# Convolutional attention block: turned maxima sent from GpSimd's queue, image work of a chunk moved ahead, first two chunks interleaved

## The edit

GpSimd issues the store of the turned maxima in place of ScalarE, in the same slot. The squares, high parts and sums of a chunk get slots of their own, up to 28 slots ahead of the chunk's begin; the image load moves with them. The fold is normalised two slots later, and one more position of a chunk turns the maxima in slot 4 instead of 3. In the prologue VectorE makes the sums and low image parts of chunks 0 and 1 that GpSimd made, the work of the two chunks is interleaved, the statistics of chunk 2 use another bank, and its matmuls, scalings and residues stand between the first maxima.

```diff
+def image_slots(g):
+    if g == LEAD or g % CHUNKS == 0:
+        return -5, (0, 1, 2), (3, 4, 5), 0, 3
+    if g % CHUNKS == 1:
+        return -15, (-13, -9, -8), (-2, 0, 1), -4, 3
+    return -28, (-22, -21, -17), (-10, -8, -7), -4, 3
+IMAGE_LOAD = at_slots(lambda load, squares, highs, sums, lows: (load,))
...
+LOWS = at_slots(lambda load, squares, highs, sums, lows: (lows,))
...
-    return 4 if any(q in (17, 25) for _, q in active((n - 1) * KT + 3)) else 3
+    return 4 if any(q in (1, 17, 25) for _, q in active((n - 1) * KT + 3)) else 3
...
-                for g, at in BEGIN.items():
-                    if slot == at - 5:
-                        load_image(g)
+                if slot in IMAGE_LOAD:
+                    load_image(IMAGE_LOAD[slot][0])
...
             queries_keys(0, (1,))
             stats(1, pro_stat)
-            rest_and_values(0)
+            rest(0)
 
             pe.wait_ge(wprep_out, 2)
             queries_keys(1)
             spread_rstd(1, pro_rstd)
-            rest_and_values(1)
-            queries_keys(2)
-            spread_rstd(2, pro_rstd)
+            all_values(0)
+            rest(1)
+            all_values(1)
             pe.wait_ge(identb_made, 1)
             for n in range(AHEAD):
                 pe.wait_ge(qk_in[n], 96)
...
                     if (n, i) == (0, 2):
-                        qkv_rest(2)
-                        turn_rstd(2)
+                        stats(2, pro_rstd)
+                    if (n, i) == (0, 3):
+                        queries_keys(2, (0,))
+                    if (n, i) == (0, 5):
+                        spread_rstd(2, pro_rstd)
+                    if (n, i) == (0, 6):
+                        queries_keys(2, (1,))
+                    if (n, i) == (1, 0):
+                        rest(2)
...
-            store_c(0)
             for slot in range(SLOTS):
...
-                if i == turn_at(n + 1) + 1 and n + 1 < STEPS:
-                    store_c(n + 1)
...
+                if slot in SQUARES:
+                    square(*SQUARES[slot])
+                if slot in HIGHS:
+                    image_high_part(*HIGHS[slot])
...
-                    if q < 3:
-                        square(g, q)
-                    elif q < 6:
-                        image_high_part(g, q - 3)
...
             chunk_sums(dve, 0)
+            image_low_parts(dve, 0)
...
+            chunk_sums(dve, 1)
...
+            image_low_parts(dve, 1)
...
-            scale(2, 0)
-            scale(2, 1)
             for n in range(AHEAD):
...
-                    if (n, i) == (0, 1):
+                    if (n, i) == (0, 3):
+                        inverse_std(2, 0, pro_rstd)
+                    if (n, i) == (0, 4):
+                        for s in range(1, STD_STEPS):
+                            inverse_std(2, s, pro_rstd)
+                    if (n, i) == (0, 6):
+                        scale(2, 0)
+                    if (n, i) == (0, 7):
+                        scale(2, 1)
                         residue(2, 0)
...
+            def store_c(n):
+                pool.wait_ge(ct_ready, n + 1)
+                pool.dma_start(Q6[PROD:PROW, n % RING, :].rearrange("a (k n) -> a k n", k=KT),
+                              cT[:, n % 2, :]).then_inc(c_stored[n % 2], 16)
...
-            image_low_parts(0)
-            pool.wait_ge(pre_step, STD_STEPS)
-            chunk_sums(pool, 1)
-            image_low_parts(1)
-            for t in range(3):
-                low_part(pool, 0, t)
-            pool.wait_ge(pre_step, 2 * STD_STEPS)
+            pool.wait_ge(l_done, 5)
             chunk_sums(pool, 2)
-            image_low_parts(2)
+            image_low_parts(pool, 2)
...
-                    if slot == at:
-                        chunk_sums(pool, g)
-                    if slot == at + 3:
-                        image_low_parts(g)
+                if slot in SUMS:
+                    chunk_sums(pool, SUMS[slot][0])
+                if i == turn_at(n + 1) + 1 and n + 1 < STEPS:
+                    store_c(n + 1)
+                if slot in LOWS:
+                    image_low_parts(pool, LOWS[slot][0])
...
-                    if slot == fold_load(p) + (2 if p % SPLIT == 1 else 5):
+                    if slot == fold_load(p) + (4 if p % SPLIT == 1 else 7):
                         normalise(p)
                         covered(p)
```

More of the change, by code:

```diff
@@ L108, with at_slots @@
 CHUNK_SPAN = 32
+def image_slots(g):
[4 more added lines that the diff above has]
+    return -28, (-22, -21, -17), (-10, -8, -7), -4, 3
+def at_slots(which):
+    return {BEGIN[g] + q: (g, k) for g in BEGIN for k, q in enumerate(which(*image_slots(g)))}
+IMAGE_LOAD = at_slots(lambda load, squares, highs, sums, lows: (load,))
+SQUARES = at_slots(lambda load, squares, highs, sums, lows: squares)
+HIGHS = at_slots(lambda load, squares, highs, sums, lows: highs)
+SUMS = at_slots(lambda load, squares, highs, sums, lows: (sums,))
+LOWS = at_slots(lambda load, squares, highs, sums, lows: (lows,))
 VALUE_SLOTS = (6, 7)
@@ L491, in chunk_sums, with image_low_parts @@
             ch.link(eng.tensor_tensor(sums[0:C, 1, :], sums[0:C, 1, :], squares[0:C, 2, :], ALU.add))
+        def image_low_parts(eng, g):
+            ch = Chain(eng, image_low, 3 * g)
+            for k in range(3):
+                eng.wait_ge(image_high, 3 * g + k + 1)
+                rows, low = (slice(0, P), 2 * k + 1) if k < 2 else (slice(C, 2 * C), 2 * k)
+                ch.link(eng.tensor_tensor(flat_rows(x_split[rows, g % 2, low, :]), block(g, k, rows=rows),
+                                          flat_rows(x_split[rows, g % 2, 2 * k, :]), ALU.subtract))
         def low_part(eng, g, t):
@@ L755, in _ @@
             store_part(1, 2)
-            for n in range(1, AHEAD + 1):
+            for n in range(1, RING):
                 load_qk(n)
@@ L759, in _ @@
                 store_part(2, t)
-            for n in range(AHEAD + 1, RING):
-                load_qk(n)
             for i in range(2):
@@ L925, in stats @@
                 pe.wait_ge(sum_step, 4 * (g + 1))
-                if bank is pro_stat:
+                if g == LEAD - 1:
+                    pe.wait_ge(rstd_done, g)
+                elif bank is pro_stat:
                     need(pe, pre_step, STD_STEPS * (g - 1) + 1)
@@ L1098, in queries_keys, with rest, all_values @@
                         qkv(g, t, i, 0, spread_in_aux=False)
-            def rest_and_values(g):
+            def rest(g):
                 qkv_rest(g)
                 turn_rstd(g)
-                if g + 1 < LEAD and g:
-                    stats(g + 1, pro_stat)
+            def all_values(g):
                 for j in (2, 3, 0, 1):
@@ L1334, in take_rtok @@
                 act.wait_ge(rtok_ready, g + 1)
+                need(act, vt_used, 2 * g)
                 act.activation(rtok[:, :], pair(g)[0][:, P:P + 4], ACT.Copy).then_inc(rtok_done, 1)
@@ L1365, in exps @@
                                ACT.Exp, scale=SCALE).then_inc(exp_done, 1)
[L1367 to L1371, removed]
             def take_o(n):
@@ L1419, in _, with chunk_std @@
                     take_weights(0, 2)
-                    square_mean(0, pro_stat)
-                    log_std(0)
-                    guess_std(0)
-            act.wait_ge(wprep_out, 2)
[L1425 to L1445, removed]
-            store_c(0)
+            def chunk_std(g, bank):
+                square_mean(g, bank)
+                log_std(g)
+                guess_std(g)
+            chunk_std(0, pro_stat)
+            act.wait_ge(wprep_out, 2)
+            take_rstd(0, pro_rstd)
+            high_part(0, 0)
+            high_part(0, 1)
+            chunk_std(1, pro_stat)
+            middle_part(0, 0)
+            middle_part(0, 1)
+            take_rtok(0)
+            high_part(0, 2)
+            middle_part(0, 2)
+            take_rstd(1, pro_rstd)
+            high_part(1, 0)
+            high_part(1, 1)
+            middle_part(1, 0)
+            middle_part(1, 1)
+            for k in range(3):
+                square(2, k)
+            take_v(0, 1)
+            take_v(0, 0)
+            for k in range(3):
+                image_high_part(2, k)
+            take_rtok(1)
+            high_part(1, 2)
+            middle_part(1, 2)
+            take_v(1, 1)
+            take_v(1, 0)
+            chunk_std(2, pro_rstd)
+            take_rstd(2, pro_rstd)
+            high_part(2, 0)
+            high_part(2, 1)
+            middle_part(2, 0)
+            middle_part(2, 1)
+            take_rtok(2)
+            high_part(2, 2)
+            middle_part(2, 2)
             for slot in range(SLOTS):
@@ L1703, in _ @@
                 inverse_std(0, s, pro_stat)
+            chunk_sums(dve, 1)
             dve.wait_ge(spread_in, 16)
             dve.tensor_copy(identb[:, :], ident[:, :]).then_inc(identb_made, 1)
[L1706 to L1721, removed]
-            scale(2, 0)
-            scale(2, 1)
+            scale(0, 0)
+            scale(0, 1)
```

(30 more changed lines are left out.)

## The program it belongs to

```python
# layer 0: three attention layers on unfolded patches, then a convolution
for wr, br, wqkv, we, be in layers:            # 3 layers
    cols = unfold(t)                           # (4, 288, 4096): 32 channels x 3x3 taps, 64x64 pixels
    y = (cols - mean) / sqrt(var + 1e-5) * ln_g + ln_b      # over the 288 rows of a pixel
    q, k, v = split((y.T @ wr.T + br) @ wqkv.T)             # 144 wide each, 8 heads of 18
    # every head: 4 spans of 1024 tokens that attend within themselves
    o = softmax(q @ k.T * 18 ** -0.5) @ v
    t = fold(we @ o + be + cols)               # sums the nine taps back into 32 channels
x = x + (g + elu(conv3x3(t, conv_w, conv_b)))  # g = groupnorm(x)
# layer 1: h = tanh(W1 u + b1); out = sum_j (W2 h + b2)[o, j] * u[j] + bias; u = unfold(groupnorm(x))
x = x + layer1(groupnorm(x))
```

## The kernel as it stood

| | |
|---|---|
| time, median of 3 (lowest to highest) | 1636.54 us (1634.13 to 1706.9) |
| time of the profiled execution | 1635.6 us |
| its span | 1633.8 us (cores: 1624.3 to 1633.8) |
| granted TensorE clock, mean of a core | 0.978 to 0.984 |
| busy: PE, DVE, ACT, POOL | 95%, 77%, 66%, 26% of the span |
| chain that ended last | PE 76%, DVE 11%, DMA 4%, ACT 3% |

### Its profile

How to read it: one execution, slowest core, us unless ns; L and a number is a source line. 1 busy time by engine, 2 the same in 40 slices (tenths; PEclk the granted TensorE clock), 3 DMA queues, 4 the chain that set the end, 5 groups by cost and what they waited for, 6 DMA issues and landing times.

```text
span 1633.8 us, 68666 instructions; the slowest of 8 cores (1624.3 to 1633.8 us)
## 1 busy us (share of the span) xinstructions
PE 1553.2 (95%) x29673; PEld 977.2 (60%) x29673; DVE 1257.6 (77%) x2502; ACT 1086.2 (66%) x2118; POOL 431.5 (26%) x512
## 2 busy tenths in 40 slices
PE   5799999999999999999999999999999999999798
PEld 3546665666566666666566566666656656665265
DVE  4698887888688788788887787887888887884243
ACT  3366776786577777687776676786778776776110
POOL 4421221232324223231332332232223152410000
PEclk9789998999999999999999999999999999999899
DMA  4322123233332233122243342142122244224220
GB/s 136 118 76 60 55 72 109 70 106 93 111 109 87 67 111 102 57 81 63 63 132 82 97 137 82 52 133 81 60 64 83 71 128 126 73 66 84 68 63 6
DMA packets 111716, 140.29 MB, mean 86 GB/s; under 512 B 41750, under 2 KB 73102, under 8 KB 111285
## 3 DMA queue, kind: packets, MB, share of 16 engines
q1 hardware_dynamic: 108469, 134.77, 28.4%
q10 hardware_dynamic: 2944, 1.13, 0.3%
HBM read 102.00 MB, written 33.05 MB: 83 GB/s over the span
## 4 chain that ended last, share of the span: by engine, by line
PE 76%; DVE 11%; DMA 4%; ACT 3%; issue 2%; SPq 2%; POOL 1%; ACTq 1%; POOLq 0%; DVEq 0%
PE score L1039 18%; PE wsum L1053 16%; PE two L1030 16%; DVE mxs L1630 8%; PE aux L975 6%; PE aux L998 5%; PE aux L1019 4%; PE score L1242 3%; DMA Q<-cT 2%; ACT Pt L1364 2%; PE aux L944 1%; PE aux L985 1%; ACTq L1370 1%; DVE cparts L1647 1%; DMA t_pad<-tnew 1%
## 5 line engine op out<-in xcount | busy, mean ns | idle before, releaser
L1630 DVE TENSOR_REDUCE mxs<-two 128x1 f32<-128x512 f32 x1536 | 1015.9, 683 | 230.8 <-PE two L1030 225.3
L1364 ACT ACTIVATE Pt<-score 128x512 f32<-128x512 f32 x1536 | 891.7, 597 | 334.6 <-PE score L1039 317.2
L1039 PE MATMUL score<-Q,K 111*32 111x512 bf16 x6144 | 621.3, 385 | 29.4 <-ACT Pt L1364 17.1
L1030 PE MATMUL two<-K,Q 108*32 108x512 bf16 x6144 | 623.8, 387 | 7.6 <-DVE mxs L1630 6.9
L1053 PE MATMUL wsum<-Pt,Vh 128*32 128x128 f32 x12288 | 587.6, 273 | 0.1
L1053 PEld LDWEIGHTS wsum<-Pt,Vh 128*32 128x32 f32 x12288 | 389.8, 110 | 200.4 <-issue 15.3
L1039 PEld LDWEIGHTS score<-Q,K 111*32 111x32 bf16 x6144 | 174.3, 95 | 195.5 <-ACT Pt L1364 126.1
L1030 PEld LDWEIGHTS two<-K,Q 108*32 108x32 bf16 x6144 | 175.8, 95 | 42.7 <-DVE mxs L1630 32.2
L1922 POOL CAST parts<-resid 128x512 bf16<-128x512 f32 (+1 forms) x63 | 31.8, 505 | 412.7 <-DVE resid L1623 412.7
L1888 POOL COPY Vh<-Vall 128x144 f32<-128x144 f32 x96 | 29.4, 307 | 387.3 <-PE wsum L1053 354.6
L975 PE MATMUL aux<-x_split,w_split 128*128 128x512 f32 (+1 forms) x322 | 112.5, 448 | 1.2 <-POOL x_split L1865 1.2
(11 more groups left out here) (186 smaller groups left out, 1050.0 us busy)
## 6 DMA issues: line engine op xcount, KB each, us to landing
qkp<-parts SPq DMA_DIRECT2D x48, 384.0 KB, 2.9
Q<-qkp SPq DMA_DIRECT2D x96, 108.0 KB
K<-qkp SPq DMA_DIRECT2D x96, 108.0 KB
o_pad<-On SPq DMA_DIRECT2D x384, 20.6 KB
blocks<-t_pad SPq DMA_DIRECT2D x112, 65.8 KB, 2.4
blocks<-t_pad SPq DMA_DIRECT2D x54, 131.5 KB, 2.8
Q<-qkp SPq DMA_DIRECT2D x96, 72.0 KB
K<-qkp SPq DMA_DIRECT2D x96, 72.0 KB
```

What stands on the lines that cost most here:

```text
L1030: last = mm(maxima_bank(e)[32 * j:32 * j + 32, :], Q6[0:PROD, b, i * P + 32 * j:i * P + 32 * j + 32], K6[0:PROD, b, half * BANK:(half + 1) ...
L1039: last = mm(score[half][32 * j:32 * j + 32, :], K6[:, b, i * P + 32 * j:i * P + 32 * j + 32], Q6[:, b, half * BANK:(half + 1) * BANK], sta ...
L1364: act.activation(Pt[:, i % 4, half * BANK:(half + 1) * BANK], score[half][:, :], ACT.Exp, scale=SCALE).then_inc(exp_done, 1)
L1630: dve.tensor_reduce(mxs[:, n % 2, half, i:i + 1], maxima_bank(e), AX_X, ALU.max).then_inc(max_done, 1)
```

## Measured

Slower: a run takes 1.2% more time than it did.

The kernel after takes 1654.49 us (median of 4, 1653.89 to 1656.46), the kernel before 1635.34 us: a ratio of 1.0123 with a 95% interval of 1.0104 to 1.0143. It is slower by 1.2%, where 1623 us, 0.8% faster, was forecast. Some executions of most kernels ran with the cores of one die at a lower clock and took 4% to 12% longer; every median here is over all executions and every ratio over the others alone, and without the slow ones the medians are 1634.1 us before, 1654.5 us after and at most 1.8 us lower than given in the experiments.

A forecast was written before the change was run, and what follows sets the result against it. TensorE was taken to bound the layers, with about 40 us to be had there; 1636.5 us less 8 us (prologue) and 6 us (layers) gave 1622.5, rounded to 1623 us, range 1606 to 1637.

The forecast's parts named there:

- the layers give 6 us: Layers: a third to a half of the 18.6 us idle for stored maxima comes back, little more elsewhere; 6 us gained.
- GpSimd sends a store as soon as its copy is ready, unless it is inside a 4 to 6 us stretch of its own: Layers, stores of the maxima: only GpSimd's own 4 to 6 us stretches delay a store; part of the 6 us gain.
- the prologue gives 8 us: Before the first score matmul: 5.2 us and about 5 us of GpSimd work removed, some 2 us given back; net 8 us.
- The stated way to the other side: Layers: late or blocked GpSimd stores hold TensorE 0.4 us more in 95 steps, adding 38 us; 1667 us, no separate chance.

## Looking back

### Why the prediction was wrong

**The main cause.** The change made the kernel slower because two in-order queues got work that waits in front of work that TensorE needs; two collisions came of it. First, image loads were moved into four slots in which SyncE already issues a fold's loads; the squares of ScalarE then waited up to 6.8 us for images and held the exponentials, at four of 96 steps, 22 us in all. Second, GpSimd, which now sends the turned maxima, stood 15.2 us at a residual sum whose image was not there; the maxima, ready at 1350.9 us, left at 1362.6 us, and TensorE waited 9.6 us, 12.8 us with what followed. With the image loads issued ahead of the fold's alone the kernel took 1635.6 us, with the residual sum 20 slots later alone 1645.3 us, with both 1621.5 us, against 1654.5 us as changed and 1635.9 us before.

**Step "the layers give 6 us": wrong in sign.** They cost 17 us (median of the cores). The term was a third to a half of the 18.6 us that stored maxima cost before, and it took for granted that ScalarE's work, moved ahead, goes where ScalarE has room. ScalarE, 66% busy before, had the room; the queue of the transfers that feed it had not. A look at the slots would have shown it: such a chunk's image load goes out 28 slots ahead (its squares 17 to 22, its high parts 7 to 10), which for the chunk that begins at slot 234 is slot 206, also a slot of a fold's loads, and SyncE needs 5.3 us to issue those seven transfers.

**Step "GpSimd sends a store as soon as its copy is ready, unless it is inside a 4 to 6 us stretch of its own": missed a longer one.** The store at the residual sum left 11.6 us after its copy was ready. The step counted GpSimd's work and not its waits: 15.2 us for the image, with the sum, its scaling and a normalisation of 6 us behind it.

**The gain away from the collisions: there, and larger than forecast.** Relieving ScalarE was part of those 6 us. In the 90 steps without a collision the change gave 18.4 us (6.9 to 22.8 us by the core), and with the stores put back on ScalarE less, by 13 us in the profiled executions and by some 7 us going by the times. Two reliefs show in the traces. ScalarE had waited for the copy of the maxima 17 times, 16.2 us in all, with squares and exponentials queued behind; after the change it never did, and with the stores put back on ScalarE but the squares left where the change put them it did once, for 1.3 us: this is the moved work's doing. TensorE's waits for exponentials, 23 times before and 23 times with the stores put back, were 6 after the change: this is the stores' doing.

**Step "the prologue gives 8 us": mis-sized, 2 us.** It was made of 10 us off the way to the first maxima and 2 us given back for the third chunk's work between the maxima, and both missed. The maxima started at 62.9 us instead of 67.6 us in the profiled cores, 4.7 us earlier (6.9 us in the median of the eight cores), not 10. From the first maxima to the first score matmul it took 27.8 us where it had been 23.0 us, 4.8 us more (5.4 us in the median), not 2. So the first score matmul came at 90.7 us instead of 90.6 us in the profiled cores, and over the eight cores the first weighted sum came 2 us earlier (median 95.3 us against 97.3 us). VectorE was busy 24.2 of 27.9 us in that stretch, 21.9 of 23.0 us before: besides 2.3 us of more work, it stood 2.6 us more, behind TensorE, which now runs the third chunk's matmuls between the maxima.

**The stated way to the other side: the right engine, the wrong shape.** The prediction's risk was that each of 95 steps holds TensorE 0.4 us more, by a late landing or a store behind a normalisation. The direction came true, and one store did stand behind a sum and a normalisation, but it was one store and not 95: with only the residual sum moved, those 12.8 us were gone. It was also the smaller part of the loss; the larger one, images behind a fold's loads, stood nowhere in the prediction. The Trainium skill, in "DMA: Bandwidth & Descriptors", section "Specifications", gives about 1 us to the first byte of a transfer issued by GpSimd and about 0.6 us for one issued by ScalarE or SyncE. An estimate from these two figures is that each store would be 0.4 us later. No run shows such a loss in the time, as the kernel with GpSimd's stores was the faster one away from the collisions, by 7 to 13 us. An extra delay is not excluded: with both collisions mended TensorE's score matmuls waited 14.3 us for the stores, against 8.2 us before.

The Trainium skill's "Perfetto Trace Analysis", section "Tensor Engine Instruction (MATMUL, LD_WEIGHTS)", says that ScalarE, VectorE and GpSimd take their instructions strictly in order. The trace agrees: the store whose data were ready waited 11.6 us behind a scaling, a normalisation and a part of a chunk that it did not need, and exponentials stood some 5 us behind a square that waited 5.5 us for its image.

### What to carry to other kernels

When work is moved to an earlier slot, or a transfer to another engine's queue, list for each engine what it now waits on and what stands behind that wait: the transfer that feeds the moved operation may be queued behind a burst of others (5.3 us for seven here). A queue that carries an urgent store must hold nothing that can wait long for a load. A change of 1% either way may be a large gain under a few large stalls: aligning the two traces by a repeated instruction showed six bad steps of 96, and two edits of order turned 1.2% slower into 0.9% faster.

### What the runs showed of the hardware

The long stall cost more than its wait. After TensorE's 9.6 us of waiting in the kernel after, its granted clock fell to the lower level (1.2 GHz) and stayed there some 8 us. The windows of that core (stretch, its us, busy us of each engine, granted clock, DMA share, GB/s):

```profile
1350.00:1355.00 5.00, 5.00 (x127) 3.24 (x116) 4.40 (x10) 4.30 (x10) 4.83 (x3) 1.00 0.05 15
1355.00:1365.00 10.00, 0.72 (x7) 0.57 (x6) 1.14 (x2) 0.38 (x1) 9.82 (x13) 0.74 0.12 40
1365.00:1369.00 4.00, 3.72 (x37) 2.23 (x38) 1.68 (x5) 1.20 (x2) 0.08 (x1) 0.50 0.29 98
1369.00:1373.00 4.00, 4.00 (x44) 2.19 (x47) 1.41 (x4) 1.79 (x5) 1.03 (x3) 0.50 0.00 0
1373.00:1380.00 7.00, 7.00 (x138) 5.03 (x134) 4.55 (x11) 4.46 (x10) 0.00 (x0) 0.96 0.18 51
```

From 1365 to 1373 us it ran 81 matmuls in 8 us at 0.50, against 127 in 5 us ahead of the stall, with other kinds of matmul among them. That fits the 12.8 us that this stall cost in all, beside a wait of 9.6 us. It happened at the shorter stalls too: after the wait of 3.9 us at step 26 the granted clock was 0.76 from 501 to 505 us and 0.85 from 505 to 510 us, 1.00 in the 11 us before.

```profile
501.00:505.00 4.00, 3.03 (x64) 2.38 (x68) 1.38 (x2) 2.90 (x6) 4.00 (x5) 0.76 0.32 100
505.00:510.00 5.00, 5.00 (x94) 3.01 (x90) 3.29 (x7) 3.75 (x7) 1.47 (x2) 0.85 0.15 41
```

A store of the maxima takes GpSimd's queue 0.59 us to issue and ScalarE's 0.73 us; the transfer issued by GpSimd landed after 2.6 us in the median (1.8 to 7.1 us). The traces hold no landing time for ScalarE's, so the two landings cannot be set side by side.
